# Joining two products with the values, twice in a unit, in an attention kernel on eight cores

## The chip, the cores and the metric

The kernel runs on the 8 cores of one Trainium2 chip. Each core has its own TensorE (PE, matrix products), VectorE (DVE), ScalarE (ACT), GpSimd (POOL) and SyncE (SP, which issues the transfers). All cores run the same program, each on two of the sixteen batch elements, and exchange nothing. The metric is the time on the device of the slowest core, in microseconds (us), as a median over runs.

## The reference, cut to what matters

```python
B, M, S2 = 16, 256, 1601          # batch, query tokens, context tokens; 128 features
H, HKV, D = 16, 4, 64             # 16 query heads share 4 key/value heads of 64 features
Q = rope(layernorm(x) @ Wq); K = rope(ctx @ Wk); V = ctx @ Wv
scores = einsum('bhqd,bhkd->bhqk', Q, K) * D ** -0.5 + rel_pos_bias[:, |q - k|]
attn = softmax(where(mask, scores, -1e9))
x = x + tanh(g_xattn) * (einsum('bhqk,bhkd->bhqd', attn, V) @ Wo)
# then a mixture of experts on layernorm(x): 8 experts, hidden size 512, the best 2 of 8
x = x + tanh(g_ffn) * moe(layernorm(x))
```

## The kernel before, in words

A core works through 8 **units** (one key/value head of one batch element each: 4 query heads of 256 queries, 1024 columns), and then through the experts. The 1601 keys are 13 tiles of 128 (the last of 65), so a unit `u` has 13 **steps** `t` = 0 to 12. Each engine runs its own instructions strictly in the order in which they are written; engines meet only at semaphores. Nothing is scheduled automatically: the order is that of the Python loops.

For a key tile `t` these things happen, one after the other:

- `scores(u, t)` on PE: two products (K1 with Q1 at line 818, K2 with Q2 at line 823) for each of two halves of 512 columns, into `st`, one of two PSUM buffers of 1024 columns, taken in turn. Before it writes tile `n` it waits until ACT has read tile `n - 2` (`e_up`). The scores of tile `t + 1` are written in step `t`.
- for the first five tiles of a unit DVE adds a bias window to `st` (`bias`, line 1143);
- `exp` on ACT (line 598) reads `st` and writes one of four buffers `E`; it waits until the product with the values of the tile four earlier is done (`pv_ps`) and POOL has summed that tile.
- `times_v(u, t)` on PE (line 843) multiplies `E` with the values and adds to the bank `op`, one half of 512 columns into 64 partitions of the bank and the other half into the other 64. In step `t` it comes for tile `t - 1`, at the step's end. The trace has four PE records for a tile, the listing of the program two.
- POOL adds the `E` tiles up (lines 465 and 470), for the denominator.

Between these stands work for the next unit. A `chunk` (line 789) is a product of queries with 320 or 480 keys into the bank pa0 or pa1, of which DVE takes the maximum (line 1118 with a bias, line 1121 without); each chunk waits for the DVE reading of the chunk two earlier (`pa_max`). Two chunks stand in each of steps 0 to 3, four in steps 4 to 9. Then `prep_round` (lines 739 to 741, six products into the bank `mp`, then three DVE instructions, lines 1091 to 1100) prepares keys and queries of a later pair of heads; `values` does the same for the values (its result is copied by ACT, line 580), and `out_proj` (line 870, bank `mp`) multiplies the finished output of the unit before, which DVE adds to X (`residual`, line 1165). Everybody who uses the bank `mp` waits until its last user's result has been read out.

On DVE the order in steps 0 to 4 is: the two chunks of the step, then the bias of tile `t + 1`, then a `prep_round` if there is one. At the end of a unit it is the bias of tile 0 of the next, in two halves.

Of the kernel before, what the change touches and what calls it, by code (L numbers as in the profile page):

```python
# [27 lines left out]
KT = (S2 + 127) // 128  # L28
# [66 lines left out]
W2_AFTER = 5  # L95
W_STEPS = {(6, 3): 0, (6, 8): 1, (7, 1): 2, (7, 4): 3, (7, 8): 4, (7, 10): 5}
W_JOBS = {1: 6, 2: 7}

DVE_SUMS = (5, 7, 9, 11, 12)


def rows(t):

    return min(128, S2 - t * 128)
# [11 lines left out]
def at_once(u, t):  # L116

    return u == 0 and t + 1 < NEAR
# [7 lines left out]
def flamingo_block(nc, x, ctxT, mask, g_x, g_f, wq, wk, wv, wo2, bias_f, bias_far, gateT, w1, b1T, w2, b2,  # L126
# [8 lines left out]
    with ctx:  # L135
# [296 lines left out]
        def _(pool):  # L432
# [59 lines left out]
            def normalise(u):  # L492
                pool.wait_ge(s["rden_up"], 2 * u + 2)
                pool.wait_ge(s["o_sb"], u + 1)
                pool.tensor_tensor(onorm[:, :], oraw[:, :], rden[:, :], ALU.mult).then_inc(s["on_up"], 1)

            def chunk_low(e):

                c = slice(e * HID, (e + 1) * HID)
                pool.wait_ge(s["w_hi"], e + 1)  # L500
                pool.tensor_tensor(W1l[:, c], stage[:, e // 2 % 2, e % 2 * HID:(e % 2 + 1) * HID], W1h[:, c], ALU.subtract)\
                    .then_inc(s["w_lo"], 1)
# [12 lines left out]
            for u in range(UNITS):  # L515
                for t in range(KT):
# [8 lines left out]
                    if (u, t) in W_STEPS:  # L525
                        chunk_low(W_STEPS[u, t])
            chunk_low(W_JOBS[1])
            normalise(UNITS - 1)
            chunk_low(W_JOBS[2])


        @block.scalar
        def _(act):
# [66 lines left out]
            def attention_out(u):  # L600
                act.wait_ge(s["pv_ps"], KT * (u + 1))
                if u:
                    act.wait_ge(s["wo_ps"], u)
                scale = 1.0 if u < UNITS - 1 else 1.0 / SUM_UNIT
                act.activation(oraw[:, :], op[:, :], ACT.Copy, scale=scale).then_inc(s["o_sb"], 1)
# [25 lines left out]
            def chunk_high(e):  # L631

                act.wait_ge(w_in[e // 2 % 2], 16 * (e // 4 + 1))
                if e == 0:

                    act.wait_ge(s["k2_in"], 64 * PAIRS)
                    act.wait_ge(s["q2_in"], 64 * PAIRS)
                    act.wait_ge(s["k1_in"], copied(PAIRS))
                    act.wait_ge(s["q1_in"], copied(PAIRS))
                w = stage[:, e // 2 % 2, e % 2 * HID:(e % 2 + 1) * HID]  # L640
                act.activation(w, w, ACT.Copy, scale=SW).then_inc(s["w_up"], 1)
                act.wait_ge(s["w_up"], e + 1)
                act.activation(W1h[:, e * HID:(e + 1) * HID], w, ACT.Copy).then_inc(s["w_hi"], 1)
# [67 lines left out]
            for n in range(NJOBS):  # L711
                gelu(n)
                if n == 0:
                    attention_out(UNITS - 1)
                if n in W_JOBS:
                    chunk_high(W_JOBS[n])

# [10 lines left out]
        def _(pe):  # L728
            frees = {}

            def take(bk, *read_out):

                if bk in frees:
                    pe.wait_ge(*frees[bk])
                frees[bk] = read_out
# [39 lines left out]
            def chunk(v, i):  # L775

                g = v % HKV
                if v == 0 and i % (QT * NCH) == 0:
                    pe.wait_ge(s["direct_up"], 3 + i // (QT * NCH))
                if i == 0:  # L780
                    if v:
                        pe.wait_ge(s["k1_in"], copied(v // 2 + 1))
                        pe.wait_ge(s["q1_in"], copied(v // 2 + 1))
                    pe.wait_ge(s["row_in"], 32 * max(v // 2 + 1, 2))
                hq, c = divmod(i, NCH)
                k0, n, _ = CHUNKS[c]
                bk = maxima_bank(v, i)
                take(bk, s["pa_max"], PA * v + i + 1)
                pe.matmul(bank[bk][:, 0:n], Q1[0:MROW + 1, g, hq * 128:(hq + 1) * 128], K1[0:MROW + 1, g, k0:k0 + n],  # L789
                          start=True, stop=True).then_inc(s["pa_ps"], 1)  # L790
# [11 lines left out]
            def scores(u, t, hf, high):  # L802

                n, r, g = KT * u + t, rows(t), u % HKV
                first = bool(high) == (t > 0)
                if hf == 0 and first:
                    if n < 2:
                        pe.wait_ge(s["pa_max"], PA)  # L810
                    else:
                        pe.wait_ge(s["e_up"], n - 1)
                cols, k = slice(hf * 512, hf * 512 + 512), slice(t * 128, t * 128 + r)
                o = stp[n % 2][0:r, cols]
                if high:
                    if t == 0 and hf == 0:
                        pe.wait_ge(s["max_in"], 16 * (u + 1))
                    last = pe.matmul(o, K1[0:XROW + 1, g, k], Q1[0:XROW + 1, g, cols], start=first, stop=not first)  # L818
                else:
                    if t == 0 and hf == 0:  # L820
                        pe.wait_ge(s["k2_in"], 64 * (u // 2 + 1))
                        pe.wait_ge(s["q2_in"], 64 * (u // 2 + 1))
                    last = pe.matmul(o, K2[:, g, k], Q2[:, g, cols], start=first, stop=not first)  # L823
                if not first and hf == 1:
                    last.then_inc(s["st_ps"], 1)
                elif not first and t == 0:
                    last.then_inc(s["st_half"], 1)

            def first_scores(u):
                for high in (0, 1):  # L830
                    for hf in range(2):
                        scores(u, 0, hf, high)

            def times_v(u, t):
                n, r, b, g = KT * u + t, rows(t), u // HKV, u % HKV
                pe.wait_ge(s["e_up"], n + 1)
                if t == 0:
                    take("op", s["o_sb"], u + 1)
                    pe.wait_ge(s["v_sb"], VROUNDS * (b + 1) if u else V_FIRST)
                if n == 2 * V_FIRST:  # L840
                    pe.wait_ge(s["v_sb"], VROUNDS)
                for hf in range(2):
                    last = pe.matmul(op[hf * D:hf * D + D, :], V[0:r, b, t, g * D:(g + 1) * D],  # L843
                                     E[0:r, n % ERING, hf * 512:hf * 512 + 512], start=(t == 0), stop=(t == KT - 1))
                last.then_inc(s["pv_ps"], 1)
# [139 lines left out]
            for u in range(UNITS):  # L985
                following = u + 1 < UNITS
                for t in range(KT):

                    chunks = list(range(PA_FROM[t], PA_FROM[t + 1])) if following else []
                    if t == KT - 1:  # L990
                        times_v(u, t - 1)
                    if t + 1 < KT:

                        for hf in range(2):
                            if hf < len(chunks):
                                chunk(u + 1, chunks[hf])
                            scores(u, t + 1, hf, 1)
                            if t + 1 < NEAR:
                                scores(u, t + 1, hf, 0)
                        if t + 1 >= NEAR:  # L1000
                            for hf in range(2):
                                scores(u, t + 1, hf, 0)
                    elif following:
                        first_scores(u + 1)
                    if t == 4 and u:
                        denominator(u - 1)
                    if (u, t) in PREP and at_once(u, t):
                        prep_round(*PREP[u, t], "mp")
                    for i in chunks[2:]:
                        chunk(u + 1, i)  # L1010
                    if t == OUT_STEP[u] and u:
                        out_proj(u - 1)
                    if KT * u + t and t < KT - 1:
                        times_v(*last_step(u, t))
                    if t == 10 and following:
                        turn_maxima(u + 1)
                    if (u, t) in PREP and not at_once(u, t):
                        prep_round(*PREP[u, t], "mp")
                    if (u, t) == (0, 0):
                        pe.wait_ge(s["rope_mul"], ROUNDS + AHEAD)  # L1020
                        filler("values", "op")
                        values(0, V_FIRST, "mp")
                    if (u, t) in V_STEPS:
                        values(1, V_STEPS[u, t], "mp")
                    if u == FRONT_UNIT and t == 4:
                        turn_tokens(0)
                    if u == FRONT_UNIT and t == 6:
                        gate_logits(0)
# [440 lines left out]
```

## Time and profile before

| what | value |
|---|---|
| median of three runs | 407.89 us (407.25 to 408.06) |
| the profiled execution | 406.33 us, span of its slowest core (core 2) 404.6 us |
| busy share of the span | PE 94%, DVE 69%, POOL 69%, ACT 48% |
| spans of the 8 cores | 401.8 to 404.6 us |
| chain that ended last | PE 82%, DVE 8%, DMA 3% of the span |

The span goes from the first to the last instruction of a core; the time of the execution has 1.7 us more around it. PE's records are longer than the distance from one to the next, since products overlap in the pipeline; so the distance between starts is the measure of what one costs, and short waits can lie inside a busy time.

### The profile page before, as it was taken

The numbers are of one execution on the slowest core, as the hardware profiler recorded it, in microseconds if no ns is written. First come the engines' busy times: TensorE is split into PE (matmuls) and PEld (weight loads), VectorE is DVE, ScalarE is ACT, GpSimd is POOL, SyncE is SP. The second block draws the span as 40 slices with busy tenths as digits, with TensorE's granted clock in tenths as the row PEclk, the third lists the DMA queues.
The fourth block names the chain that finished last, engine by engine and source line by source line (L and its number), as shares of the span: only waits on it lengthen the run. The fifth ranks groups of instructions, "written<-read, shape, count | busy, mean of one in ns | idle before, by whom it ended". The sixth has DMA issues, their size and how long they took to land.

```text
span 404.6 us, 6050 instructions; the slowest of 8 cores (401.8 to 404.6 us)
## 1 busy us (share of the span) xinstructions
PE 379.5 (94%) x2094; PEld 182.3 (45%) x2094; DVE 279.2 (69%) x702; ACT 194.2 (48%) x269; POOL 279.2 (69%) x142
## 2 busy tenths in 40 slices
PE   0789889999999999999999999999999889999997
PEld 0576643422433243434442443324233223689996
DVE  6889898958895886668867859666774707743422
ACT  4462244257334525463446244543743567887541
POOL 9273459988998998588869987996999876120000
PEclk9999999999999999999999999999999969999999
DMA  6869721742300552122015333505001010000000
GB/s 139 262 183 179 227 85 28 211 95 52 130 1 8 127 146 53 28 58 97 2 42 128 111 71 113 156 2 191 19 0 54 0 52 3 0 2 2 15 0 15
DMA packets 13526, 31.18 MB, mean 77 GB/s; under 512 B 2052, under 2 KB 3342, under 8 KB 13496
## 3 DMA queue, kind: packets, MB, share of 16 engines
q1 hardware_dynamic: 13496, 30.80, 28.0%
q8 instruction: 17, 0.28, 0.3%
q14 instruction: 13, 0.11, 0.1%
HBM read 22.72 MB, written 0.33 MB: 57 GB/s over the span
## 4 chain that ended last, share of the span: by engine, by line
PE 82%; DVE 8%; DMA 3%; issue 2%; ACT 2%; SPq 1%; POOL 0%; DVEq 0%; ACTq 0%
PE op L843 25%; PE pa L789 12%; PE st L818 11%; PE st L823 11%; PE pa L933 7%; DMA stage<-in_wq 3%; PE mp L739 3%; PE mp L859 2%; PE mp L741 2%; PE mp L740 2%; DVE pm L1121 2%; PE mp L870 2%; DVE junk L1118 2%; PE st L739 2%; PE st L740 2%
## 5 line engine op out<-in xcount | busy, mean ns | idle before, releaser
L470 POOL TENSOR_TENSOR esum<-esum,E 128x1024 f32<-128x1024 f32 (+1 forms) x83 | 195.6, 2357 | 21.7 <-ACT E L598 13.9
L598 ACT ACTIVATE E<-st 128x1024 f32<-128x1024 f32 (+1 forms) x104 | 106.3, 1023 | 155.6 <-PE st L823 81.9
L843 PE MATMUL op<-E,V 128*64 128x512 f32 (+1 forms) x416 | 111.8, 621 | 0.0
L1121 DVE TENSOR_REDUCE pm<-pa 128x1 f32<-128x481 f32 x112 | 68.4, 650 | 10.0 <-PE pa L789 8.6
L818 PE MATMUL st<-Q,K 66*128 66x512 f16 (+1 forms) x208 | 74.1, 385 | 0.5 <-ACT E L598 0.5
L789 PE MATMUL pa<-K,Q 65*128 65x320 f16 x224 | 73.5, 337 | 0.8 <-issue 0.4
L823 PE MATMUL st<-Q,K 128*128 128x512 f16 (+1 forms) x208 | 68.2, 384 | 0.0
L1118 DVE CUSTOM_DVE_ANT_0 junk<-pa,WB 128x320 f32<-128x320 f32 x112 | 50.8, 488 | 21.3 <-PE pa L789 19.8
L1143 DVE SCALAR_TENSOR_TENSOR st<-WB,anyb,st 128x512 f32<-128x512 f32 (+1 forms) x48 | 48.0, 1016 | 14.7 <-PE st L818 13.8
L789 PEld LDWEIGHTS pa<-K,Q 65*128 65x128 f16 x224 | 21.1, 96 | 65.0 <-DVE pm L1118 34.4
L843 PEld LDWEIGHTS op<-E,V 128*64 128x64 f32 (+1 forms) x416 | 21.4, 136 | 34.6 <-issue 29.6
L652 ACT ACTIVATE arena<-st,b_sb 128x256 f32<-128x256 f32 x64 | 25.1, 475 | 15.8 <-PE st L741 15.7
L933 PE MATMUL pa<-arena 128*128 128x128 f32 x256 | 30.9, 275 | 0.0
L823 PEld LDWEIGHTS st<-Q,K 128*128 128x128 f16 (+1 forms) x208 | 20.3, 100 | 22.4 <-issue 6.0
L465 POOL TENSOR_TENSOR esum<-E 128x1024 f32<-128x1024 f32 x8 | 18.9, 2364 | 16.4 <-ACT E L598 16.4
L818 PEld LDWEIGHTS st<-Q,K 66*128 66x128 f16 (+1 forms) x208 | 19.9, 100 | 22.4 <-ACT E L598 10.2
L933 PEld LDWEIGHTS pa<-arena 128*128 128x128 f32 x256 | 29.7, 192 | 0.1
L1291 DVE SCALAR_TENSOR_TENSOR X<-pa,wsel,X 128x128 f32<-128x128 f32 x32 | 9.6, 343 | 27.4 <-PE pa L933 27.4
L739 PE MATMUL st<-xnT,arena 128*128 128x256 f16 x64 | 17.5, 273 | 0.0
L740 PE MATMUL st<-xnT,arena 128*128 128x256 f16 x64 | 17.4, 272 | 0.0
L741 PE MATMUL st<-xnT,arena 128*128 128x256 f16 x64 | 17.4, 272 | 0.0
L453 POOL TENSOR_TENSOR arena<-arena 128x256 f32<-128x256 f32 (+1 forms) x14 | 9.8, 725 | 10.7 <-DVE arena L1086 10.7
(166 smaller groups left out, 479.5 us busy)
## 6 DMA issues: line engine op xcount, KB each, us to landing
WB<-bias_rel SPq DMA_DIRECT2D x8, 1536.0 KB, 9.0
K<-arena SPq DMA_DIRECT2D x23, 200.1 KB, 3.7
Q<-arena SPq DMA_DIRECT2D x23, 128.0 KB, 2.3
stage<-in_w SPq DMA_DIRECT2D x4, 512.0 KB, 4.1
arena<-in_w SPq DMA_DIRECT2D x4, 512.0 KB, 7.6
arena<-in_ctxT SPq DMA_DIRECT2D x2, 512.0 KB, 6.0
arena<-in_rope_k SPq DMA_DIRECT2D x2, 512.0 KB, 9.5
stage<-in_wq SPq DMA_DIRECT2D x2, 512.0 KB, 9.9
```

Source lines behind the costliest of these rows:

```text
L470: pool.tensor_tensor(acc[0:r], acc[0:r], E[0:r, n % ERING, :], ALU.add).then_inc(s["sum_up"], 1)
L598: act.activation(E[0:r, n % ERING, :], stp[n % 2][0:r, :], ACT.Exp).then_inc(s["e_up"], 1)
L739: pe.matmul(o, ah, bh, start=True, stop=False)
L740: pe.matmul(o, al, bh, start=False, stop=False)
L789: pe.matmul(bank[bk][:, 0:n], Q1[0:MROW + 1, g, hq * 128:(hq + 1) * 128], K1[0:MROW + 1, g, k0:k0 + n], start=True, stop=True).then_inc(s[ ...
L818: last = pe.matmul(o, K1[0:XROW + 1, g, k], Q1[0:XROW + 1, g, cols], start=first, stop=not first)
L823: last = pe.matmul(o, K2[:, g, k], Q2[:, g, cols], start=first, stop=not first)
L843: last = pe.matmul(op[hf * D:hf * D + D, :], V[0:r, b, t, g * D:(g + 1) * D], E[0:r, n % ERING, hf * 512:hf * 512 + 512], start=(t == 0), ...
L933: last = pe.matmul(bank[bk][:, j * 128:(j + 1) * 128], hid[n % HBUF][:, t], W2[:, w], start=(c == 0), stop=(c == HC - 1))
L1118: dve.tensor_tensor_reduce(junk[:, i % 2, 0:n], src, WB[v % 2][:, j, a:a + n], 1.0, -3.0e38, ALU.add, ALU.max, pm[:, hq, c:c + 1]).then_in ...
L1121: dve.tensor_reduce(pm[:, hq, c:c + 1], src, AX.X, ALU.max).then_inc(s["pa_max"], 1)
L1143: dve.scalar_tensor_tensor(p3, WB[u % 2][:, j0:j0 + nj, t * 128:t * 128 + w], anyb[:, b:b + 1], p3, ALU.mult, ALU.add).then_inc(s["bias_do ...
```

## The change

`times_v` of tile 0 is no longer issued in step 1 but in step 2, just ahead of that of tile 1. `times_v` of tile 10 is no longer issued at the end of step 11 but at the start of step 12, just ahead of that of tile 11. No instruction is added or dropped, and the order on DVE, ACT, POOL and SP stays the same.

```diff
+TWO_STEP, LEFT_OUT = 2, (1, KT - 2)
...
                     if t == KT - 1:
+                        times_v(u, t - 2)
                         times_v(u, t - 1)
...
                     if t == OUT_STEP[u] and u:
                         out_proj(u - 1)
-                    if KT * u + t and t < KT - 1:
+                    if t == TWO_STEP:
+                        times_v(u, t - 2)
+                    if KT * u + t and t < KT - 1 and t not in LEFT_OUT:
                         times_v(*last_step(u, t))
```

First place: PE in unit 1, from the end of step 1 to the end of step 2 (the same order stands in units 2, 4, 5 and 6, and with more work between in units 0 and 3, and without chunks in unit 7). `op<-E,V` is `times_v`, `pa<-K,Q` a chunk, `st<-Q,K` scores of a tile. Before:

```order
L818 MATMUL st<-Q,K 128x512
L823 MATMUL st<-Q,K 128x512
L843 MATMUL op<-E,V 64x512 [waits v_sb,o_sb,e_up]
L843 MATMUL op<-E,V 64x512
L789 MATMUL pa<-K,Q 128x320 [waits pa_max]
L818 MATMUL st<-Q,K 128x512 [waits e_up]
L823 MATMUL st<-Q,K 128x512
L789 MATMUL pa<-K,Q 128x320 [waits pa_max]
L818 MATMUL st<-Q,K 128x512
L823 MATMUL st<-Q,K 128x512
L843 MATMUL op<-E,V 64x512 [waits e_up]
L843 MATMUL op<-E,V 64x512
```

The same place in the changed kernel, whose lines are three further down (843 is 846 there):

```order
L821 MATMUL st<-Q,K 128x512
L826 MATMUL st<-Q,K 128x512
L792 MATMUL pa<-K,Q 128x320 [waits pa_max]
L821 MATMUL st<-Q,K 128x512 [waits e_up]
L826 MATMUL st<-Q,K 128x512
L792 MATMUL pa<-K,Q 128x320 [waits pa_max]
L821 MATMUL st<-Q,K 128x512
L826 MATMUL st<-Q,K 128x512
L846 MATMUL op<-E,V 64x512 [waits v_sb,o_sb,e_up]
L846 MATMUL op<-E,V 64x512
L846 MATMUL op<-E,V 64x512 [waits e_up]
L846 MATMUL op<-E,V 64x512
```

The product of tile 0 has moved behind the chunks and the scores of tile 3, so these follow the scores of tile 2 directly.

Second place: PE in unit 1, end of step 11 and start of step 12 (the same stands in unit 3). `mp<-wo_sb,oraw` is `out_proj`, `mp<-arena` a `prep_round` of 65 columns. Before:

```order
L870 MATMUL mp<-wo_sb,oraw 128x128 [waits const_in,on_up,mT_sb]
L870 MATMUL mp<-wo_sb,oraw 128x128 x3
L843 MATMUL op<-E,V 64x512 [waits e_up]
L843 MATMUL op<-E,V 64x512
L739 MATMUL mp<-arena 128x65 [waits ctx_lo,ctx_hi,y_up]
L740 MATMUL mp<-arena 128x65
L741 MATMUL mp<-arena 128x65
L739 MATMUL mp<-arena 128x65
L740 MATMUL mp<-arena 128x65
L741 MATMUL mp<-arena 128x65
L843 MATMUL op<-E,V 64x512 [waits e_up]
L843 MATMUL op<-E,V 64x512
```

The same place in the changed kernel:

```order
L873 MATMUL mp<-wo_sb,oraw 128x128 [waits const_in,on_up,mT_sb]
L873 MATMUL mp<-wo_sb,oraw 128x128 x3
L742 MATMUL mp<-arena 128x65 [waits ctx_lo,ctx_hi,y_up]
L743 MATMUL mp<-arena 128x65
L744 MATMUL mp<-arena 128x65
L742 MATMUL mp<-arena 128x65
L743 MATMUL mp<-arena 128x65
L744 MATMUL mp<-arena 128x65
L846 MATMUL op<-E,V 64x512 [waits e_up]
L846 MATMUL op<-E,V 64x512
L846 MATMUL op<-E,V 64x512 [waits e_up]
L846 MATMUL op<-E,V 64x512
```

The product of tile 10 has moved behind the `prep_round`, which now follows `out_proj` directly. In the other six units nothing stands between the two products here, before as after, and the order there does not change. So PE's order changes at ten places: the first in all 8 units, the second in units 1 and 3.

## Rows read from the trace of the kernel before

**Rows 1.** The cores, from first to last instruction; the slowest
```profile
core 2: 404.6 us, clock 0.992
```

**Rows 2.** Timeline of PE, unit 0, steps 11 and 12: start us, us, what
```profile
85.21 1.94 PE L843 MATMUL op<-E,V 128*64 128x512 f32 x8
87.08 0.60 PE L823 MATMUL st<-Q,K 128*128 128x512 f16 x2
```

**Rows 3.** Timeline, unit 2: tiles 0 to 3 on DVE, ACT and PE (PEld: weight loads)
```profile
127.68 0.75 DVE L1143 SCALAR_TENSOR_TENSOR st<-WB,anyb,st 128x512 f32<-128x512 f32 x1
...
128.46 1.02 ACT L598 ACTIVATE E<-st 128x1024 f32<-128x1024 f32 x1 [4.38 <-DVE st L1143]
...
129.16 1.28 DVE L1143 SCALAR_TENSOR_TENSOR st<-WB,anyb,st 128x1024 f32<-128x1024 f32 x1
...
129.54 0.10 PEld L818 LDWEIGHTS st<-Q,K 66*128 66x128 f16 x1 [0.16 <-ACT E L598]
...
130.41 0.38 PE L823 MATMUL st<-Q,K 128*128 128x512 f16 x1
130.48 1.02 ACT L598 ACTIVATE E<-st 128x1024 f32<-128x1024 f32 x1
...
130.72 1.08 PE L843 MATMUL op<-E,V 128*64 128x512 f32 x4
...
131.74 0.31 PE L789 MATMUL pa<-K,Q 65*128 65x320 f16 x1
...
131.88 0.38 PE L818 MATMUL st<-Q,K 66*128 66x512 f16 x1
```

**Rows 4.** Timeline, unit 5: exponential of tile 1, scores of tile 3
```profile
246.79 1.02 ACT L598 ACTIVATE E<-st 128x1024 f32<-128x1024 f32 x1 [0.48 <-DVE st L1143]
...
248.20 0.38 PE L818 MATMUL st<-Q,K 66*128 66x512 f16 x1
```

**Rows 5.** Timeline, unit 1: the same two
```profile
91.40 1.02 ACT L598 ACTIVATE E<-st 128x1024 f32<-128x1024 f32 x1
...
93.28 0.38 PE L818 MATMUL st<-Q,K 66*128 66x512 f16 x1
```

**Rows 6.** Timeline, unit 1, end of step 11 and start of step 12
```profile
123.85 1.08 PE L843 MATMUL op<-E,V 128*64 128x512 f32 x4
123.95 0.48 DVE L1165 SCALAR_TENSOR_TENSOR X<-mp,gates,X 128x256 f32<-128x256 f32 x1 [1.42 <-PE mp L870]
...
124.86 0.20 PE L739 MATMUL mp<-arena 128*128 128x65 f16 x1
...
125.14 1.08 PE L843 MATMUL op<-E,V 128*64 128x512 f32 x4
```

**Rows 7.** Timeline, unit 3, step 1: copy of values, product of tile 0
```profile
170.00 0.60 ACT L580 ACTIVATE V<-mp 128x512 f32<-128x512 f32 x1
...
170.62 0.65 PE L843 MATMUL op<-E,V 128*64 128x512 f32 x2
```

**Rows 8.** Timeline, unit 0, step 2: last reading of mp, next round into it
```profile
56.20 0.43 DVE L1100 TENSOR_TENSOR arena<-mp,arena 128x256 f32<-128x256 f32 x1
...
57.39 0.27 PE L739 MATMUL mp<-arena 128*128 128x256 f16 x1
```

**Rows 9.** Timeline, unit 7: tile 1, tile 3, a norm, PE after its wait
```profile
314.36 1.03 ACT L598 ACTIVATE E<-st 128x1024 f32<-128x1024 f32 x1
...
316.03 0.39 PE L818 MATMUL st<-Q,K 66*128 66x512 f16 x1
...
319.01 3.26 DVE L1182 TENSOR_SCALAR arena<-X,mv,rstd 128x128 f32<-128x128 f32 x2 [0.61 <-ACT rstd L551]
...
325.46 0.69 PE L879 MATMUL mp<-ident,arena 128*128 128x128 f32 x2 [2.55 <-ACT rden L614]
```

**Rows 10.** Two stretches: us, busy us (count) by engine, granted clock, DMA share, GB/s
```profile
53.00:57.00 4.00, 2.97 (x17) 1.15 (x16) 3.83 (x8) 2.32 (x3) 2.55 (x2) 1.00 0.41 159
325.40:328.00 2.60, 2.54 (x8) 1.09 (x10) 0.10 (x1) 2.44 (x7) 2.45 (x2) 0.50 0.00 0
```

## The prediction

> **What bounds the kernel now.** I read the cores first: the slowest spans 404.6 us at a clock close to full [rows 1], and its profiled execution took 406.33 us, 0.4% under the median of 407.89. All sums below are made against 406.33 and carried to the median as a ratio. The table of busy shares has PE at 94%; the chain of work that ended last is PE for 82%, and through the units it leaves PE only for moments. So PE sets the pace of the units: an instruction that makes PE wait there costs its wait, one that is shortened gives its gain. But busy time on PE hides short waits, so I then read the timeline at the places where the order changes: what does each product that moves stand in front of now, and would the work behind it be ready if it came earlier?
>
> **Joining: what a pair saves.** In the trace two tiles' products already stand together, at the end of step 11. From the first start to the next product it is 87.08 - 85.21 = 1.87 us [rows 2]. A tile alone takes 131.74 - 130.72 = 1.02 us, and there is a gap ahead of it: the product before it starts at 130.41, and one of 512 columns occupies 0.22 us (a chunk of 320 columns starts 0.14 before the product behind it, 131.74 to 131.88; 0.14 x 512/320 = 0.22), so it could follow at 130.63 and starts at 130.72 [rows 3]. Taking one tile's product out of its place therefore frees 1.02 + 0.09 = 1.11 us, and setting it beside another costs 1.87 - 1.02 = 0.85. A join gives 0.26 us, if nothing waits.
>
> The Trainium skill has a rule that speaks for this change (TensorEngine Tiling (Array Packing), section Key Properties): changing the tiling mode of the array, not just the tile, drains TensorE. These products write 64 columns of the array and their neighbours 128, so each tile alone is a change there and back. The trace agrees as far as a pair costs less than two singles, by 2 x 1.02 + 0.09 - 1.87 = 0.26 us [rows 2, 3]. By that rule alone the change could only gain; that is the first rival.
>
> **First place, tile 0 (8 units): what the product was covering.** The scores of tile 3 need the buffer that the exponential of tile 1 is reading. That exponential ends a chain which does not depend on the product moved: the second half of the first bias runs on DVE to 128.43, then come two chunks, the bias of tile 1 from 129.16 to 130.44, and the exponential from 130.48 to 131.50. PE hears of an exponential's end 0.06 us later (128.46 + 1.02 = 129.48, weight load at 129.54). So the scores of tile 3 can't start before 131.56. They start at 131.88, 0.32 us later [rows 3]. Without tile 0's product ahead of them they would be up at 131.88 - 1.11 = 130.77 and wait 0.79 us. They are then only 0.32 us earlier than before, and the pair behind them costs 0.85 us more than tile 1's product alone: step 2 ends 0.85 - 0.32 = 0.53 us later. The chunk ahead doesn't wait longer than that: DVE is through with the chunk two earlier by about 131.0, one reading after 130.44.
>
> Nothing gives it back: PE is the pace behind it, and the bias of tile 3 stands on DVE behind work that runs till later than the scores of tile 3 end. The same formula, 0.85 minus the slack of the scores of tile 3, for the other units:
> - Unit 5: exponential to 247.81, ready 247.87, scores at 248.20, slack 0.33, so +0.52 [rows 4]. Unit 6 has the same pattern and distances, unit 4 lies 0.04 on the cheaper side. With unit 2 these are four units of about 0.52: **+2.1 us**.
> - Unit 1: ready at 91.40 + 1.02 + 0.06 = 92.48, scores at 93.28, slack 0.80 [rows 5]: **+0.05**. Here PE's chunk after the first scores came late, which gave DVE a start.
> - Unit 3: six products with the values of the other batch element stand in each step, so the scores have slack enough. These products themselves now follow the scores of tile 2 and need the bank that ACT reads out until 170.60. They could start at 170.62 - 0.09 = 170.53 and start at about 170.65 [rows 7]. Wait 0.12, gain 0.26: **-0.1**.
> - Unit 0: a round into mp follows the scores of tile 3. It would come at 57.39 - 1.11 = 56.28 and must wait until the last round is read, 56.63 + 0.05 = 56.68 [rows 8]: wait 0.40, gain 0.26, so +0.14 at once. DVE then runs up to 0.3 us ahead, and in step 4 PE's chunks wait for DVE by some tenths, which may give as much back. I take **0**, with bounds of -0.26 and +0.14.
> - Unit 7 has no chunks. Scores of tile 3 ready at 315.39 + 0.06 = 315.45, start 316.03, slack 0.58, so +0.27. But soon after PE waits 2.55 us, till 325.46, at the end of a chain that runs through DVE's norm of 319.01 and ACT, in which neither tile 3's scores nor tile 0's product stands. The 0.27 lies inside that wait: **0** [rows 9]. Were that wait not there, it would cost 0.27.
>
> **Second place, tile 10 (units 1 and 3).** In six units the two products adjoin already, and nothing changes. In these two a round into mp stands between. It now follows out_proj directly, whose result DVE is still reading out of mp: until 123.95 + 0.48 = 124.43 [rows 6]. Until now tile 10's product, from 123.85 to 124.86, covered just that. After the change the round can start at 124.43 + 0.05 = 124.48 at the earliest; it takes 125.14 - 124.86 = 0.28, so the pair starts at 124.76 and ends its 1.87 at 126.63. Before, tile 11's product ended at 125.14 + 1.02 = 126.16. That is +0.47 us, twice: **+0.9 us**. What is late next is the first scores of the next unit, and with them its whole chain. That the round's DVE part now comes earlier brings nothing; it was not waited for.
>
> **The buffers** don't bind further: tile 0's product is over before step 3, and the exponential of tile 4, which reuses its buffer, needs scores written in step 3. The same holds for tile 10 and the next unit's tile 1. POOL's sums wait for exponentials, whose times in steps 0 to 2 hardly move. No transfer moves.
>
> **Sum.** 2.1 + 0.05 - 0.1 + 0 + 0 + 0.9 = +2.95 us, say 3.0. 409.3 against 406.33 is a ratio of 1.0074; of the median, 410.9 us.
>
> **The rivals.**
> 1. *Joining is all that counts* (faster). Ten joins of 0.26 give -2.6 us: 405.3. For it speaks the price of the pair, above. It needs the exponential of tile 1 to be done 0.8 us sooner than the chain of DVE and ACT now lets it; it decides when the slack of the scores of tile 3 exceeds 0.85 us. Slack is 0.32 in unit 2. Chance 6%.
> 2. *The delay is made but regained* (no change). If the chunks of steps 4 to 9 wait for DVE inside PE's busy time, a later PE finds them read, and each unit's half microsecond shrinks. For it: four chunks a step with readings on DVE. Against it: DVE is idle again by step 4 and waits for PE's chunks, so it moves with PE. Fully regained in all units, 2.1 us goes and the unit 3 gain and the second place stay, 0.8: 408.7; with the second place regained too, 407.9. Chance 10% for this down to 409.2.
> 3. *The second place doesn't wait* (smaller loss). If mp were free in time, +0.9 turns into -0.5: sum +1.5, 409.4. The row of DVE's reading makes this unlikely; 6%.
> 4. *The clock drops in the new waits* (larger loss). After PE's wait of 2.55 us the granted clock of 325.40 to 328.00 is 0.50, the level of 1.2 GHz of the two, while over 53 to 57 us, with a wait of 1.03, it stays at 1.00 [rows 10]. The new waits are 0.8 us or less, in work as dense, so I expect no drop. Half speed for the six us that it lasts there would cost some 3 us a time, 15 for five waits: 423. Chance 3%.
>
> **How the numbers follow.** The forecast of a loss of 2 to 4.3 us holds 75%: 409.9 to 412.2 by the median, with 410.9 the likeliest. The bounds come from unit 0 (-0.26 to +0.14), from a reading of 0.1 us too little or too much in six waits, and from a partial regain. The 80% range reaches down to 409.2, to take in the third rival and part of the second. A measurement of this kernel tells a change from none at about 0.2%, which is 0.8 us. Slower by more than that: 0.75 + 0.06 + 0.03 and a part of the second rival, 0.86 together. Same 0.08, faster 0.06.
>
> **What the changed profile would show.** In units 2, 4, 5 and 6 PE (or its weight load) waits some 0.8 us for the exponential ahead of the scores of tile 3, and eight value products stand together behind them with 1.87 us to the next product; step 1 to 3 together are half a microsecond longer. In units 1 and 3 PE waits about 0.55 us for the residual ahead of the round of 65 columns. Unit 7's wait of 2.55 is 0.27 shorter. I am wrong if the exponential of tile 1 comes earlier against the first scores than now, if a pair behind the scores does not take 1.87, or if the units' ends do not lie later by the half microseconds made at their start.

## The result, and the profile after

The changed kernel takes 409.88 us (median of 6 runs), the kernel before 407.91 in the same session: a ratio of 1.0049, with a 95% interval of 1.0033 to 1.0065. It is slower, by about 2.0 us. Forecast were +3.0 us and 410.9, in a range of 409.2 to 412.2. One run in six of each kernel took about 450 us or more, in a slow state in which some cores have a lower granted clock; ratios, intervals and means over cores leave such runs out.

The cores first; the slowest of the changed kernel is again core 2 (it was at 404.6, [rows 1]):

```profile
core 2: 408.4 us, clock 0.992
```

Its profiled execution took 410.16 us. The difference of the two spans, 3.8 us, is not yet the price of the change, since the start of a core scatters: the first scores of unit 0 begin at 48.73 us on this core before and at 50.93 after, between 47.2 and 49.8 on the eight cores before and between 47.9 and 50.9 after. So I measure from unit to unit. The last key tile of a unit has 65 keys, and its product comes once a unit, in step 0 of the next. Timeline of PE of the changed kernel, this product of units 0 to 6 (start us, us, what):

```profile
91.86 1.08 PE L846 MATMUL op<-E,V 65*64 65x512 f32 x4
...
130.98 1.08 PE L846 MATMUL op<-E,V 65*64 65x512 f32 x4
...
170.72 1.08 PE L846 MATMUL op<-E,V 65*64 65x512 f32 x4
...
211.74 1.08 PE L846 MATMUL op<-E,V 65*64 65x512 f32 x4
...
248.71 1.08 PE L846 MATMUL op<-E,V 65*64 65x512 f32 x4
...
283.52 1.08 PE L846 MATMUL op<-E,V 65*64 65x512 f32 x4
...
317.69 1.08 PE L846 MATMUL op<-E,V 65*64 65x512 f32 x4
```

In the kernel before the same seven start at 89.72, 128.27, 167.47, 208.11, 244.59, 278.86 and 312.50. The distances, and what the prediction gave for them:

| stretch (named by its unit) | before | after | difference | forecast |
|---|---|---|---|---|
| 0, from the first scores | 40.99 | 40.93 | -0.06 | 0 |
| 1 | 38.55 | 39.12 | +0.57 | +0.05 + 0.47 |
| 2 | 39.20 | 39.74 | +0.54 | +0.53 |
| 3 | 40.64 | 41.02 | +0.38 | -0.1 + 0.47 |
| 4 | 36.48 | 36.97 | +0.49 | +0.49 |
| 5 | 34.27 | 34.81 | +0.54 | +0.52 |
| 6 | 33.64 | 34.17 | +0.53 | +0.52 |
| sum | | | +2.99 | +2.95 |

The other seven cores give the same lengths within 0.1 us for unit 0 and 0.05 for the rest; the sum is +2.88 to +3.00 on the eight cores, +2.95 in the mean. Between the scores of tile 4 and the end of its unit the delay of units 2, 4, 5 and 6 stays as it is, within 0.01 us.

The first place, timeline of unit 2, the stretch of [rows 3]:

```profile
131.87 1.28 DVE L1149 SCALAR_TENSOR_TENSOR st<-WB,anyb,st 128x1024 f32<-128x1024 f32 x1
...
132.67 0.59 ACT L608 ACTIVATE oraw<-op 128x512 f32<-128x512 f32 x1
...
133.12 0.38 PE L826 MATMUL st<-Q,K 128*128 128x512 f16 x1
133.19 1.02 ACT L601 ACTIVATE E<-st 128x1024 f32<-128x1024 f32 x1
133.77 0.10 PEld L792 LDWEIGHTS pa<-K,Q 65*128 65x128 f16 x1 [0.76 <-DVE pm L1127]
133.77 0.31 PE L792 MATMUL pa<-K,Q 65*128 65x320 f16 x1 [0.27 <-DVE pm L1127]
...
134.26 0.39 PE L821 MATMUL st<-Q,K 66*128 66x512 f16 x1 [0.18 <-ACT E L601]
...
135.38 1.94 PE L846 MATMUL op<-E,V 128*64 128x512 f32 x8
137.25 0.38 PE L792 MATMUL pa<-K,Q 65*128 65x481 f16 x1
```

The exponential of tile 1 ends at 133.19 + 1.02 = 134.21 and the scores of tile 3 start at 134.26. With nothing to wait for they would have started at 133.12 + 0.22 + 0.14 = 133.48, so PE loses 0.78 us; 0.79 were forecast. The row's own figures are smaller, 0.27 and 0.18, for two reasons: a busy time runs past the next start, and a part of the wait falls on the chunk, which DVE's reading of the chunk two earlier holds up first. The pair takes 137.25 - 135.38 = 1.87 us. The exponential of tile 1 starts at 133.19, just behind two things at once: DVE's bias, which ends at 131.87 + 1.28 = 133.15, and ACT's own copy of the last unit's output (line 608), which starts at 132.67 and lasts 0.59. The prediction named only the first; in this unit they bind alike, so by these rows a faster bias alone would not have removed the wait here.

The second place, timeline of unit 1, the stretch of [rows 6]:

```profile
126.17 0.48 DVE L1171 SCALAR_TENSOR_TENSOR X<-mp,gates,X 128x256 f32<-128x256 f32 x1 [1.42 <-PE mp L873]
...
126.71 0.20 PE L742 MATMUL mp<-arena 128*128 128x65 f16 x1 [0.58 <-DVE X L1171]
...
126.99 1.94 PE L846 MATMUL op<-E,V 128*64 128x512 f32 x8
...
128.86 0.39 PE L826 MATMUL st<-Q,K 128*128 128x512 f16 x1
```

DVE reads mp until 126.65, the round starts at 126.71 after a wait of 0.58 us, and the pair takes 128.86 - 126.99 = 1.87 us. In [rows 6] tile 10's product, and no wait, stood between.

In unit 7 PE waits at both sides, timeline of PE, against [rows 9]:

```profile
320.64 0.39 PE L821 MATMUL st<-Q,K 66*128 66x512 f16 x1 [0.36 <-ACT E L601]
...
330.64 0.44 PE L882 MATMUL mp<-ident,arena 128*128 128x128 f32 x2 [2.27 <-ACT rden L617]
```

The new wait for the exponential ends at 320.64, and the old wait of 2.55 us has become 2.27. From 317.69 to 330.64 it is 12.95 us, where it was 325.46 - 312.50 = 12.96.

From 330.64 to the end it is 77.8 us, and was 79.1 before. This tail has only three lengths in the profiles of the two kernels and of those below without fillers, 72 cores in all: 76.1 us on 21 cores, 77.7 to 77.9 on 44, and 79.1 to 79.3 on 7. They go with the granted clock after the long wait. Stretches of core 2 (us, busy us by engine, granted clock, DMA share, GB/s), the kernel before:

```profile
325.10:331.70 6.60, 6.24 (x16) 1.80 (x18) 0.42 (x1) 3.74 (x8) 6.45 (x4) 0.50 0.23 79
331.90:335.00 3.10, 3.10 (x16) 0.96 (x12) 1.65 (x4) 1.58 (x2) 0.10 (x1) 1.00 0.03 5
```

and the changed kernel:

```profile
20.80:24.20 3.40, 3.40 (x19) 2.66 (x17) 3.18 (x5) 0.91 (x2) 1.64 (x3) 0.50 0.60 108
...
331.50:334.70 3.20, 3.20 (x9) 0.55 (x7) 0.42 (x1) 2.36 (x5) 3.05 (x3) 0.50 0.00 0
334.90:340.00 5.10, 5.10 (x26) 1.98 (x25) 1.65 (x4) 2.08 (x3) 3.21 (x2) 1.00 0.30 103
```

The tail of 79.1 has the lower clock for about twice as long as the one of 77.8. A core's mean clock over the run is a good sign of its tail, but not a sure one. On 66 of the 72 cores 1.000 goes with the first length, 0.995 to 0.996 with the second, and 0.990 to 0.992 with the third. The six others, among them cores 2 and 6 of the changed kernel, lost clock before the first scores as well, as the first of the rows above shows: both are at 0.992 with a tail of 77.8. So what this tail costs is drawn anew in each run and on each core.

### The profile page after: what moved, and what is told of

The parts are those of the page before. It is cut to its first block, busy times and chain, and to the rows that moved or that the text cites. A ratio compares the mean times of both kernels' runs of the same rounds, so it can differ in the third digit from the quotient of the medians.

```text
span 408.4 us, 6050 instructions; the slowest of 8 cores (404.2 to 408.4 us)
## 1 busy us (share of the span) xinstructions
PE 378.9 (93%) x2094; PEld 183.7 (45%) x2094; DVE 279.8 (69%) x702; ACT 194.3 (48%) x269; POOL 278.9 (68%) x142
## 4 chain that ended last, share of the span: by engine, by line
PE 79%; DVE 14%; ACT 3%; issue 3%; DMA 0%; POOL 0%; DVEq 0%; SPq 0%; ACTq 0%
PE op L846 23%; PE pa L792 10%; PE st L821 9%; PE st L826 9%; PE pa L936 7%; DVE st L1149 3%; PE mp L742 3%; DVE pm L1127 2%; DVE junk L1124 2%; ACT E L601 2%; PE mp L862 2%; PE mp L873 2%; PE mp L744 2%; PE mp L743 2%; PE st L742 2%
## 5 line engine op out<-in xcount | busy, mean ns | idle before, releaser
L846 PE MATMUL op<-E,V 128*64 128x512 f32 (+1 forms) x416 | 109.5, 618 | 0.0
L742 PE MATMUL mp<-arena 128*128 128x256 f16 (+2 forms) x56 | 14.7, 268 | 3.4 <-DVE X L1171 1.2
L480 POOL TENSOR_TENSOR arena<-arena 128x1024 f16<-128x1024 f32 (+1 forms) x8 | 13.8, 1727 | 5.6 <-ACT arena L562 5.6
L742 PE MATMUL st<-xnT,arena 128*128 128x256 f16 x64 | 17.5, 273 | 0.0
```

Of the source, the lines that this page charges most:

```text
L742: pe.matmul(o, ah, bh, start=True, stop=False)
```

## The experiments

Each was timed together with the kernel before on the same chip, in one of three sessions, whose medians for it were 407.66, 407.83 and 407.24 us.

### One place at a time

Only the second place:

```diff
-TWO_STEP, LEFT_OUT = 2, (1, KT - 2)
+LEFT_OUT = (KT - 2,)
...
-                    if t == TWO_STEP:
-                        times_v(u, t - 2)
```

> Only the second place is changed: the product of tile 10 stands beside that of tile 11, behind the round of 65 columns, in units 1 and 3; tiles 0 and 1 as in the kernel before. My account (the product covered DVE's reading of mp): PE waits 0.55 to 0.58 us for the residual twice, units 1 and 3 are 0.47 us longer each, +0.95 us, 408.8. Rival (joining alone counts): two joins of 0.26, -0.5 us, 407.4.

Measured: 408.12 us, ratio 1.0008 (0.9989 to 1.0026). The time alone can't tell +0.95 from nothing. The timelines can: unit 1 goes from 38.55 to 39.07 us and unit 3 from 40.64 to 41.14, and all other stretches are as before within 0.03. That is +0.52 and +0.50, each with PE's wait for the residual. Timeline of PE, slowest core:

```profile
125.29 0.20 PE L742 MATMUL mp<-arena 128*128 128x65 f16 x1 [0.58 <-DVE X L1169]
...
125.58 1.94 PE L846 MATMUL op<-E,V 128*64 128x512 f32 x8
```

Only the first place:

```diff
-TWO_STEP, LEFT_OUT = 2, (1, KT - 2)
+TWO_STEP, LEFT_OUT = 2, (1,)
...
                     if t == KT - 1:
-                        times_v(u, t - 2)
                         times_v(u, t - 1)
```

> Only the first place is changed: tiles 0 and 1 stand together in step 2 of all eight units; tile 10 as before. My account: the units grow by what the profile of the changed kernel shows less the second place, that is 0.07 us (unit 1), 0.54 (2), -0.1 (3), 0.49 (4), 0.54 (5), 0.54 (6), with -0.07 in unit 0: +2.0 us up to unit 7. If the shorter wait of unit 7 also makes the clock fall less often or for less long there, 0.8 us comes back at the end: 409.1. If it doesn't, 409.9. Rival (joining alone): -2.1, 405.8.

Measured: 409.13 us, ratio 1.0031 (1.0013 to 1.0049). Units 0 to 6, as means over the eight cores: -0.08, +0.03, +0.54, -0.11, +0.48, +0.54 and +0.54, +1.94 us. The two places add up: 1.02 and 1.94 make 2.96, and the whole change has 2.95 by the same means. "Joining alone counts", -2.1 us, is out.

### Does unit 7 hide a part of the loss?

The units lose 3.0 us and the time 2.0. The first suspect was unit 7: its shorter wait might spare the clock's drop (theory C in the expectations). So the join was made everywhere but there, and there alone:

```diff
 # everywhere but in unit 7
-                    if t == TWO_STEP:
+                    if t == TWO_STEP and u < UNITS - 1:
                         times_v(u, t - 2)
-                    if KT * u + t and t < KT - 1 and t not in LEFT_OUT:
+                    if KT * u + t and t < KT - 1 and (t not in LEFT_OUT or (u, t) == (UNITS - 1, 1)):
```

> The changed kernel, but unit 7 keeps the order of the kernel before; all other joins stand. Theory C (the shorter wait in unit 7 is what makes the measured loss 2.0 instead of the 3.0 that the units lose): PE's wait ahead of the turned tokens is 2.55 us again, the clock falls on every core, and the time is +3.0 us against the kernel before, about 1 us above the changed kernel. Rival (the missing 1 us is scatter of the start and of the clock, or the unit joins give less on the other chips): same as the changed kernel, +2.0.

Measured: 409.66 us, ratio 1.0052 (1.0034 to 1.0070). Its interval covers the changed kernel's 1.0049, and its eight profiled cores all have the tail of 77.8.

```diff
 # in unit 7 alone, against the kernel before
-                    if KT * u + t and t < KT - 1:
+                    if t == TWO_STEP and u == UNITS - 1:
+                        times_v(u, t - 2)
+                    if KT * u + t and t < KT - 1 and (u, t) != (UNITS - 1, 1):
```

> Only unit 7 has the join of tiles 0 and 1; everything else as in the kernel before. Theory C: PE's wait ahead of the turned tokens falls from 2.55 to about 2.3 us, no unit is longer, the clock stays up on some of the cores, and the time is 0.5 to 1 us under the kernel before. My prediction as it stands (the 0.27 us lies inside the wait and nothing hangs on it): no change, 407.9.

Measured: 406.83 us, ratio 0.9990 (0.9965 to 1.0015); no unit is longer. Neither run shows theory C at the size that I gave it. The listed clocks of all timed cores show a smaller effect of the same sign. The clock stays at 1.000 on 39% of the cores with the join in unit 7 (103 of 264: the changed kernel, this one, the first place alone and the filled wait below), and on 28% of those with the wait of 2.55 us (254 of 912: the kernel before in two sessions, and four others). At 1.6 us a drop that is about 0.2 us. A clock of 0.992 or less is on 9% of the former and 16% of the latter, which is another 0.1. But two of the latter, which slow the units and keep the wait of 2.55 us (the second place alone, and everywhere but in unit 7), lie in between: 30% of their 184 cores at 1.000 and 10% at 0.992 or less. So the shorter wait explains at most about a third of the missing microsecond, and that it is the cause is not shown.

### Taking the clock's drop away

Sixteen products of ones by ones keep PE busy in the long wait of unit 7; they are extra work, nothing of the computation is changed (the line that sets their number is left out here):

```diff
                     if u == FRONT_UNIT and t == 4:
+                        filler("front", "pa0")
                         turn_tokens(0)
```

> The kernel before, with 16 filler products (ones by ones into the unused bank pa0, about 1.8 us) in PE's wait of 2.55 us in unit 7, ahead of the turned tokens. Theory C (the drop of the granted clock after this wait costs the tail 1.6 us on most cores and 3.1 on some): the clock stays up on all cores, the tail from the turned tokens is 76.1 us on each, and the time falls by 1.4 to 2 us, to about 406. Rival (the drop has another cause, or the fillers delay PE): no change or slower.

> The changed kernel with the same 16 fillers. If the tail's clock is what hides part of the loss, this kernel and the one before with fillers differ by what the units lose, 2.96 us, in the time too (409.0 against 406.0). If the loss in the units is otherwise only 2.0, they differ by 2.0.

Measured: 406.60 us for the kernel before with fillers (ratio 0.9969, 0.9947 to 0.9991) and 409.56 for the changed kernel with fillers (1.0051, 1.0025 to 1.0078). The medians are 2.96 us apart, the ratios 0.0082, which is 3.3 us. The clock is 0.999 or 1.000 on 97% and 95% of their cores, and the tail is 76.1 to 76.3 us on all sixteen profiled ones. Timelines of PE, first the kernel before with fillers:

```profile
313.59 1.08 PE L843 MATMUL op<-E,V 65*64 65x512 f32 x4
...
323.94 3.84 PE L795 MATMUL pa<-ones 128*128 128x128 f32 x32
327.61 0.38 PE L879 MATMUL mp<-ident,arena 128*128 128x128 f32 x2
```

then the changed kernel with fillers:

```profile
319.59 1.08 PE L846 MATMUL op<-E,V 65*64 65x512 f32 x4
...
330.20 3.84 PE L798 MATMUL pa<-ones 128*128 128x128 f32 x32
333.88 0.38 PE L882 MATMUL mp<-ident,arena 128*128 128x128 f32 x2
```

I had taken a filler for 0.11 us; it is two records and 0.23. The sixteen last 3.67 us and outlast the wait, and this made them a test of something else. With the wait gone nothing covers unit 7's join: from 313.59 to 327.61 it is 14.02 us, from 319.59 to 333.88 it is 14.29, 0.27 more. That is the price that the prediction named for unit 7 "were that wait not there". The two kernels should then differ by 2.99 + 0.27 = 3.26 us, more than the 2.96 that was expected of them; the means over all cores of the timed runs, 403.08 and 406.40, differ by 3.3. Once the clock stays up, nothing of the units' loss is missing in these means, within their error of 0.2.

### A join that keeps the cover

In units 1 and 3 tile 11's product is ready at the end of step 11. Pulled forward, it joins tile 10's and leaves it where it covers DVE's reading:

```diff
-                    if t == KT - 1:
+                    if t == KT - 1 and u not in (1, 3):
                         times_v(u, t - 1)
...
                     if KT * u + t and t < KT - 1:
                         times_v(*last_step(u, t))
+                    if t == KT - 2 and u in (1, 3):
+                        times_v(u, t)
```

> The kernel before, but in units 1 and 3 the product of tile 11 is pulled forward to the end of step 11, beside that of tile 10 and ahead of the round of 65 columns: the same join, and the product still covers DVE's reading of mp. My account (a join gives 0.26 us where nothing waits): units 1 and 3 are 0.26 us shorter each, -0.5 us. Rival (a join costs or gives nothing, and the loss in the change comes from it): no change or longer units.

Measured: 407.21 us, ratio 1.0002 (0.9974 to 1.0029); unclear by the time. Unit 1 takes 38.31 us instead of 38.55, -0.24, and unit 3 40.49 instead of 40.64, -0.15, on all cores. Timeline of its slowest core, unit 1:

```profile
125.95 1.94 PE L843 MATMUL op<-E,V 128*64 128x512 f32 x8
126.06 0.48 DVE L1167 SCALAR_TENSOR_TENSOR X<-mp,gates,X 128x256 f32<-128x256 f32 x1 [1.42 <-PE mp L870]
...
127.82 0.20 PE L739 MATMUL mp<-arena 128*128 128x65 f16 x1
```

In unit 3, and not in unit 1, one more round into mp follows behind the next scores. Timeline of unit 3, same core:

```profile
207.94 0.23 DVE L1102 TENSOR_TENSOR arena<-mp,arena 128x65 f32<-128x65 f32 x1
...
208.22 0.30 PE L739 MATMUL mp<-arena 128*65 128x256 f16 x1
```

It starts 0.05 us after DVE's last reading of the round before it, 207.94 + 0.23 = 208.17, and is 0.07 later than its distance from the scores in the kernel before would put it. So tile 11's product had covered a reading too, a nearly tight one: this wait is most of the 0.1 us that unit 3 gives less.

The same pair of neighbours, at the same two places, is 0.24 and 0.15 us of gain here and about 0.5 of loss in the change. Only which of the two products was moved differs.

### Joining the denominator

```diff
-                    if t == 4 and u:
+                    if t == 4 and u and u not in (2, 4, 5, 6):
                         denominator(u - 1)
...
                     for i in chunks[2:]:
                         chunk(u + 1, i)
+                    if t == 4 and u in (2, 4, 5, 6):
+                        denominator(u - 1)
```

> The kernel before, but in step 4 of units 2, 4, 5 and 6 the denominator's products (64 columns as well) stand behind the last two chunks, beside the product of tile 3. A join of 0.26 us each; the second of the two chunks now comes 1 us earlier and waits about 0.15 us for DVE. My account: these four units are 0.1 us shorter each, -0.4 us in all, 407.2. Rival (the denominator covered DVE's readings and the wait eats the join): no change.

Measured: 406.45 us, ratio 0.9981 (0.9961 to 1.0000). Units 2, 4, 5 and 6 are 0.10 to 0.12 us shorter each, 0.44 in all. Timeline of PE, unit 2, core 2:

```profile
139.80 0.72 PE L789 MATMUL pa<-K,Q 65*128 65x481 f16 x2
140.44 1.08 PE L859 MATMUL mp<-esum,ones 128*64 128x512 f32 x4
```

The two chunks now take 0.64 us up to the next product, where they took 0.51 (138.66 to 139.17 in the kernel before): a join of about 0.26 less a new wait of 0.13.

### Useless work in the place of the cover

The changed kernel with six products of ones by ones in step 1 of units 2, 4, 5 and 6:

```diff
                     if t == OUT_STEP[u] and u:
                         out_proj(u - 1)
+                    if t == 1 and u in (2, 4, 5, 6):
+                        pe.wait_ge(s["o_sb"], u)
+                        filler("cover", "op")
```

> The changed kernel, with 6 products of ones by ones in step 1 of units 2, 4, 5 and 6, where tile 0's product stood (into the free bank op, 32-bit, about 0.23 us each, 1.4 us in all): useless work in the place of the cover. The scores of tile 3 wait 0.79 us there for the exponential of tile 1. My account: of the 1.4 us (and 0.1 of gap) only what exceeds the wait shows, so each of the four units is about 0.6 us longer than in the changed kernel, and not 1.4, and the wait for the exponential is gone. Rival (the loss comes from something else than this wait, such as later products or sums): each is 1.4 us longer.

Measured: 411.48 us, ratio 1.0118 (1.0092 to 1.0144). Against the changed kernel the four units are longer by 0.62, 0.66, 0.54 and 0.55 us, not by 1.4. Timeline of PE, unit 2, slowest core:

```profile
132.08 0.38 PE L826 MATMUL st<-Q,K 128*128 128x512 f16 x1
132.30 1.57 PE L798 MATMUL op<-ones 128*128 128x128 f32 x12
133.71 0.30 PE L792 MATMUL pa<-K,Q 65*128 65x320 f16 x1
133.85 0.38 PE L821 MATMUL st<-Q,K 66*128 66x512 f16 x1
```

The fillers take 133.71 - 132.30 = 1.41 us, and neither the chunk nor the scores of tile 3 wait any more. Some 0.8 us of useless work cost nothing, which is the wait.

### A faster version

Ten fillers instead of sixteen, on the kernel before:

> The kernel before with 10 fillers instead of 16 in PE's wait of unit 7: 2.3 us, so they end before the 2.55 us are over. Unit 7 stays at 12.96 us, the clock stays up and the tail is 76.1 us on all cores: 1.4 to 1.5 us under the kernel before. If the fillers leave too long a wait again, the clock falls as before and nothing is gained.

Measured: 404.78 us, ratio 0.9951 (0.9932 to 0.9970). Unit 7 is 12.97 us, the clock is 0.999 or 1.000 on all 56 timed cores, and the tail 76.1 to 76.2 us. The mean over all cores falls by 1.28 us (402.84 to 401.56) where 1.4 to 1.5 were expected; the time falls by more, 2.0 us by the ratio, presumably because its slowest core no longer draws the long tail. Timeline of PE, slowest core:

```profile
323.84 2.50 PE L795 MATMUL pa<-ones 128*128 128x128 f32 x20
326.47 0.44 PE L879 MATMUL mp<-ident,arena 128*128 128x128 f32 x2
```

And all that was found, together: the ten fillers, the forward join, the denominator, and of the change only units 0 and 3:

```diff
+                    if t == 2 and u in (0, 3):
+                        times_v(u, 0)
-                    if KT * u + t and t < KT - 1:
+                    if KT * u + t and t < KT - 1 and not (t == 1 and u in (0, 3)):
                         times_v(*last_step(u, t))
```

> The kernel before with only those joins that cover nothing: tile 11 pulled forward to tile 10 in units 1 and 3 (-0.39 us measured), the denominator beside tile 3 in units 2, 4, 5 and 6 (-0.44 us measured), tiles 0 and 1 together in units 0 and 3 alone (-0.2 us by the units of the changed kernel), and the 10 fillers (-1.45): -2.5 us, 405.2, faster than both kernels.

Measured: 404.25 us, ratio 0.9932 (0.9909 to 0.9956), 2.8 us faster than the kernel before by the ratio; its mean over all cores, 400.66, is 0.9 below that of the fillers alone. Units 0 to 6 of its cores add up to 1.03 to 1.07 us less than before, where the expectations had 1.03 for the joins.

## Why the prediction was right, and where it was off

**What bounds the kernel, and the price of a join.** Right. PE sets the pace of the units; what a unit lost at its start was not regained in it, but for unit 0. A pair takes 1.87 us wherever it stands, behind scores and behind a round, and a join where nothing waits is worth 0.24 (unit 1 of the forward join); 0.26 were forecast.

**The rule on the tiling mode** (the Trainium skill, TensorEngine Tiling (Array Packing), section Key Properties): the trace agrees with it as far as joined products cost less. As the only thing that counts it would have made the change faster, and it did not: the joins were a gain or a loss by what the moved product had covered. That the 0.26 us are the price of the change of width was not isolated. What speaks for it: in the filled wait the fillers, 32-bit too but 128 columns wide, follow the scores without the gap of 0.09 (132.08 + 0.22 = 132.30), and the denominator's product, into another bank, joins as well as one with the values: the two together take 142.31 - 140.44 = 1.87 us.

**First place.** Right in mechanism and in size: 0.54, 0.49, 0.54 and 0.53 us in units 2, 4, 5 and 6 against 0.53, 0.49, 0.52 and 0.52. The filled wait shows that the loss is PE's idle time and nothing that comes later. Two details were off. More than half of the wait falls on the chunk ahead of the scores (it starts at 133.77, not at 133.12 + 0.22 = 133.34), which I had seen as harmless; it is, since the exponential ends later. And the wait printed for the exponential is 0.18 us, not the 0.8 that I told the reader to look for; the distance between starts shows the rest.

**Units 0, 1 and 3.** Unit 0 came out at -0.05 to -0.10 where I took 0. Its wait for the round is there (0.24 in the row's own figure); the scores of tiles 4 and 5 are 0.17 late, as +0.14 had it, and those of tile 6 are 0.08 early, as the lower bound supposed. Units 1 and 3 are right within 0.05.

**Second place.** Right, slightly undersized: 0.52 and 0.50 alone, where 0.47 was worked out.

**Unit 7.** The 0.27 us do lie in the long wait, which fell from 2.55 to 2.27, and come out when that wait is filled. That nothing hangs on the length of this wait may not be quite right: with the shorter wait more cores kept their clock, though that it is the cause is not shown.

**From the sum to the time.** This is the step that missed. The units lose 2.88 to 3.00 us on every core, and the time came out 2.0 longer (interval 1.35 to 2.65). That is at the very edge of the inner range, 409.9 to 412.2. The wide range reached down to 409.2 for a second place without a wait and for a partial regain, and neither came about; that 409.88 lies inside it is in part luck.

I had carried the sum to the median as if start and tail were fixed, though the granted clock of the tail, which I had looked at only as a danger of new waits, already varied from core to core in the kernel before. The tail has three lengths, 1.3 to 1.6 us apart. The means over all timed cores are 403.7 before (536 cores of two sessions) and 406.0 after (40 cores), 2.3 apart; within one session, the join everywhere but in unit 7 gives 2.2 (405.9 against 403.7). Between cores of the same mean clock the difference is larger: at 0.996 the means are 403.7 and 406.35, 2.7 apart, and at 1.000 they are 402.3 and 404.9, 2.6 apart, with standard errors of 0.2 and 0.3. With the clock held up by fillers the means are 3.3 apart, as the units have it. So about a third of a microsecond of the missing one is the clock's draw. The rest I can't assign: it is no more than the scatter of the start and of five runs, and than the distance between sessions (in the third the kernel before has a mean of 402.8, 0.9 lower, though the profile of the ten fillers, from that session, has the same unit lengths). Whether the change itself makes the clock fall less often, 40 cores are too few to tell: 26% of the cores before and 14 of 40 after stay at 1.000, 18% and 4 of 40 are at 0.992 or less.

Of the rivals, "joining is all that counts" is refuted by both single places, "made but regained" by the unit lengths, "the second place doesn't wait" by the wait of 0.58 us. No clock fell in the new waits, on any profiled core. There is no regain in steps 4 to 9 in any unit but 0.

## What to carry to other kernels

Before you move an instruction to save a switch, ask what it covers where it stands: find the release time of the next thing behind it, and compare its slack with what is taken away. A join pays when the slack is larger than what the pair costs more than a single (0.85 us here), and if the place is tight, see whether the other partner can move instead; here it did at one of the two kinds of place. And in a kernel whose pieces are the same on every core, measure a change of half a per cent by the distances between fixed instructions; the time itself showed 2 us of 3.

## What the runs showed of the hardware

- After PE's one long wait (2.55 us, for a chain through DVE and ACT) the granted clock falls to 0.50, the 1.2 GHz level, on most cores (all 8 in the profile of the kernel before, 31 of 40 in the five profiles with this wait), not on the others, at the same instruction of the same program. It costs 1.6 us, or 3.0 to 3.2, of the tail. With 2.3 us of fillers in that wait it stayed at full speed on every core, and the kernel was 0.5% faster.
- The stretch from one unit's last product to the next has the same length, to 0.08 us, on all eight cores and in all profiles with the same order in it, in units 1 to 6, but for one core that lost 1.05 us in unit 5 of one run. The scatter of the time comes from the start (the first scores lie between 47.2 and 52.6 us), from unit 0 on a few cores (up to 1.1 us) and from the clock in the tail.
